# A two-layer transformer kernel: the first layer's opening written out per engine, and products of the identity ahead of the first scores

## The diff under test

The anchors of the work done once, the place of the feed-forward tiles and the shared first pairs are replaced: every engine gets a list for the opening, written out task by task (it covers pairs 0 and 1 and begins pair 2), and the list of one pair follows, leaving out what has been done. The feed-forward takes one tile per pair, from pair 0 on. The scale of the input's quantisation is worked out before the second half of the latent is copied, and its spacing between the low parts of K and Q. Each quantisation has block columns of its own, and buffers are laid out in another order, so that the two weight matrices of the ternary feed-forward are made absolute in place. Fourteen products of the identity with itself stand before TensorE's list, and six products of ternary weights before the first turn of the row maxima in layer 1; no result of them is read.

```diff
-            blk = s0("blk", [P, 4, T // FP4_BLOCK])
+            blks = [s0(f"blk_{name}", [P, 4, n // FP4_BLOCK]) for name, n in (("x", T), ("gu", 6 * C), ("down", I))]
...
-            SETUP = {(("turned", 0, 0), ("copy", 0, 0)): ["bias0"], (("turned", 1, 1), ("copy", 1, 1)): ["bias1"],
...
-            TILE_AT = {(1, 0): 0, (2, 0): 1, (3, 0): 2, (4, 0): 3, (4, 1): 4, (5, 0): 5, (6, 0): 6, (7, 0): 7}
+            TENSOR_START = [
+                ("bias1",), ("scores", 0, 0), ("scores", 1, 0), ("w1",), ("K", 1, 0), ("turned", 0, 0), ("w2",), ("scores", 1, 1), ("bias0",), ("xq0",), ("K", 1, 1),
+                ("scores", 2, 0), ("w4",), ("xq1",), ("scores", 3, 0), ("turned", 1, 0), ("product", 0, 0), ("scores", 3, 1), ("turned", 1, 1), ("scores", 4, 0),
...
+            SCALAR_START = [
+                ("exp", 0, 0), ("w1",), ("bias1",), ("K", 1, 0), ("copy", 0, 0), ("w2",), ("exp", 1, 0), ("bias0",), ("xq0",), ("exp", 1, 1), ("w4",), ("xq1",),
...
+            VECTOR_START = [
+                ("K", 0, 0), ("K", 0, 1), ("spacing", 0), ("Q", 0, 0), ("Q", 0, 1), ("max", 0, 0), ("scale", 1), ("max", 1, 0), ("K", 1, 0), ("max", 1, 1),
+                ("spacing", 1), ("max", 2, 0), ("max", 3, 0), ("copy", 1, 0), ("copy", 1, 1), ("max", 3, 1), ("max", 4, 0), ("invert", 0, 0), ("K", 1, 1),
...
+            def all_tasks(start, each_pair):
+                yield from start
+                begun = set(start)
+                for it in range(2, PAIRS + 2):
+                    for kind, ahead, *rest in each_pair:
+                        pair = it + ahead
+                        if pair < PAIRS:
+                            task = (kind, TPB * pair + rest[0], rest[1]) if kind in ("scores", "turned", "product", "exp", "copy", "max") else (kind, pair, *rest)
+                            if task not in begun:
+                                yield task
...
-                for kind, *which in with_setup(TENSOR_PAIR, 0):
+                for n in range(14):
+                    nc.tensor.matmul(side[:, 0:P], ident[:, :], ident[:, :], start=True, stop=True)
+
+                for kind, *which in all_tasks(TENSOR_START, TENSOR_PAIR):
...
-                for kind, dst in (("xn", xnT), ("lat", latT)):
+                def copied(kind, dst):
                     filled(dve, (kind, 1))
                     frees(nc.vector.tensor_copy(dst[:, BANK:T], at_slot((kind, 1))[:, 0:BANK]), (kind, 1))
+                copied("xn", xnT)
+                dve.wait_ge(xn0_set, 2)
+                fp4_scale(dve, quants[0][0], quant_cols[0], fq_dve, 0)
+                copied("lat", latT)
...
                 for t in range(1, QT):
                     down(t)
+                for n in range(6):
+                    nc.tensor.matmul(misc[:, 0:P], W2T[:, 0, :], W1T[:, 0:P], start=True, stop=True)
                 nm_transpose(0)
```

More of the change, by code:

```diff
@@ L173, in two_layers @@
             s1 = lambda name, shape, dt=F32: sb(name, shape, dt, first)
+            w4_raw = s1("w4_raw", [P, 4, C])
+            W1_raw = s1("W1_raw", [P, F])
+            W2_raw = s1("W2_raw", [P, F])
+            wgu_raw = s1("wgu_raw", [P, 6, C])
+            wd_raw = s1("wd_raw", [P, I])
             xn_tok = s1("xn_tok", [P, TILES, C])
@@ L176, in two_layers @@
             fp_e = s1("fp_e", [P, T])
[L177 to L181, removed]
             first.close()
@@ L263, in two_layers @@
-            TILE_AT = {(1, 0): 0, (2, 0): 1, (3, 0): 2, (4, 0): 3, (4, 1): 4, (5, 0): 5, (6, 0): 6, (7, 0): 7}
-            TENSOR_PAIR = [
[L267 to L274, removed]
@@ L275, in two_layers @@
-            SCALAR_PAIR = [
[L276 to L280, removed]
@@ L281, in two_layers @@
-            VECTOR_PAIR = [
[L282 to L287, removed]
@@ L289, in every_pair @@
-            def every_pair(table):
-                for it in range(-1, PAIRS + 2):
-                    for kind, ahead, *rest in table:
-                        pair = it + ahead
[L294 to L311, removed]
+            TENSOR_START = [
+                ("bias1",), ("scores", 0, 0), ("scores", 1, 0), ("w1",), ("K", 1, 0), ("turned", 0, 0), ("w2",), ("scores", 1, 1), ("bias0",), ("xq0",), ("K", 1, 1),
+                ("scores", 2, 0), ("w4",), ("xq1",), ("scores", 3, 0), ("turned", 1, 0), ("product", 0, 0), ("scores", 3, 1), ("turned", 1, 1), ("scores", 4, 0),
+                ("gate",), ("product", 1, 0), ("product", 1, 1), ("up",), ("turned", 2, 0), ("scores", 5, 0), ("turned", 3, 0), ("Q", 1, 0), ("V", 1, 0),
+                ("scores", 5, 1), ("r", 0, 0), ("product", 2, 0), ("product", 3, 0), ("turned", 3, 1), ("scores", 6, 0), ("turned", 4, 0), ("Q", 1, 1),
+                ("turned", 5, 0), ("product", 3, 1), ("tile gate", 0), ("scores", 7, 0), ("scores", 7, 1), ("tile up", 0), ("out", 0, 0), ("V", 1, 1),
+                ("scores", 8, 0), ("scores", 9, 0), ("down",), ("turned", 5, 1), ("product", 4, 0), ("product", 5, 0), ("product", 5, 1), ("turned", 6, 0),
+                ("scores", 9, 1), ("abs",), ("K", 2, 0), ("turned", 7, 0), ("product", 6, 0), ("scores", 10, 0), ("r", 0, 1), ("tile hidden", 0), ("K", 2, 1),
+                ("turned", 7, 1), ("turned", 8, 0), ("scores", 11, 0), ("turned", 9, 0), ("product", 7, 0), ("product", 7, 1), ("tile down", 0), ("scores", 11, 1),
+                ("turned", 9, 1), ("Q", 2, 0), ("scores", 12, 0), ("tile up", 1), ("turned", 10, 0), ("scores", 13, 0), ("turned", 11, 0)]
@@ new lines, in two_layers @@
+            SCALAR_START = [
+                ("exp", 0, 0), ("w1",), ("bias1",), ("K", 1, 0), ("copy", 0, 0), ("w2",), ("exp", 1, 0), ("bias0",), ("xq0",), ("exp", 1, 1), ("w4",), ("xq1",),
+                ("exp", 2, 0), ("copy", 1, 0), ("exp", 3, 0), ("K", 1, 1), ("copy", 1, 1), ("exp", 3, 1), ("gate",), ("up",), ("copy", 2, 0), ("exp", 4, 0),
+                ("copy", 3, 0), ("Q", 1, 0), ("exp", 5, 0), ("r", 0, 0), ("V", 1, 0), ("tables", 11), ("tables", 4), ("copy", 3, 1), ("exp", 5, 1), ("copy", 4, 0),
+                ("Q", 1, 1), ("exp", 6, 0), ("copy", 5, 0), ("tile gate", 0), ("exp", 7, 0), ("exp", 7, 1), ("tile up", 0), ("V", 1, 1), ("tables", 1), ("copy", 5, 1),
+                ("down",), ("exp", 8, 0), ("copy", 6, 0), ("exp", 9, 0), ("abs",), ("K", 2, 0), ("copy", 7, 0), ("exp", 9, 1), ("r", 0, 1), ("tile hidden", 0),
+                ("copy", 7, 1), ("copy", 8, 0), ("K", 2, 1), ("exp", 10, 0), ("copy", 9, 0), ("exp", 11, 0), ("copy", 9, 1), ("exp", 11, 1), ("Q", 2, 0),
+                ("tile up", 1), ("copy", 10, 0), ("exp", 12, 0), ("copy", 11, 0), ("exp", 13, 0), ("V", 2, 0), ("tile gate", 1), ("Q", 2, 1), ("exp", 13, 1),
+                ("copy", 11, 1), ("exp", 14, 0), ("r", 1, 0), ("copy", 12, 0), ("exp", 15, 0), ("copy", 13, 0), ("exp", 15, 1), ("exp", 16, 0), ("copy", 13, 1),
+                ("V", 2, 1), ("copy", 14, 0), ("K", 3, 0), ("exp", 17, 0), ("exp", 17, 1), ("copy", 15, 0), ("K", 3, 1), ("tile hidden", 1), ("r", 1, 1),
+                ("exp", 18, 0), ("copy", 15, 1), ("copy", 16, 0), ("exp", 19, 0), ("copy", 17, 0), ("Q", 3, 0)]
@@ new lines, in two_layers @@
+            VECTOR_START = [
+                ("K", 0, 0), ("K", 0, 1), ("spacing", 0), ("Q", 0, 0), ("Q", 0, 1), ("max", 0, 0), ("scale", 1), ("max", 1, 0), ("K", 1, 0), ("max", 1, 1),
+                ("spacing", 1), ("max", 2, 0), ("max", 3, 0), ("copy", 1, 0), ("copy", 1, 1), ("max", 3, 1), ("max", 4, 0), ("invert", 0, 0), ("K", 1, 1),
+                ("copy", 3, 0), ("max", 5, 0), ("scale", 2), ("Q", 1, 0), ("max", 5, 1), ("copy", 3, 1), ("max", 6, 0), ("spacing", 2), ("copy", 5, 0), ("Q", 1, 1),
+                ("normalise", 0, 0), ("max", 7, 0), ("max", 7, 1), ("hidden step", 0, 1), ("max", 8, 0), ("invert", 0, 1), ("copy", 5, 1), ("max", 9, 0),
+                ("hidden step", 0, 2), ("out", 0, 0), ("hidden step", 0, 3), ("max", 9, 1), ("copy", 7, 0), ("K", 2, 0), ("max", 10, 0), ("copy", 7, 1), ("tables", 3),
+                ("copy", 9, 0), ("max", 11, 0), ("K", 2, 1), ("tile down", 0), ("max", 11, 1), ("normalise", 0, 1), ("copy", 9, 1), ("max", 12, 0), ("Q", 2, 0),
+                ("tables", 15), ("tables", 13), ("copy", 11, 0), ("max", 13, 0), ("max", 13, 1), ("max", 14, 0), ("copy", 11, 1), ("invert", 1, 0), ("Q", 2, 1),
+                ("hidden step", 1, 1), ("max", 15, 0), ("normalise", 1, 0), ("out", 0, 1), ("max", 15, 1), ("copy", 13, 0), ("out", 1, 0), ("max", 16, 0),
+                ("hidden step", 1, 2), ("copy", 13, 1), ("hidden step", 1, 3), ("max", 17, 0), ("max", 17, 1)]
@@ new lines, in two_layers @@
+            TENSOR_PAIR = [
+                ("Q", 0, 1), ("scores", -1, 5, 1), ("V", 0, 0), ("tile gate", -1), ("scores", -1, 6, 0), ("turned", -1, 3, 1), ("product", -1, 0, 0),
+                ("product", -1, 1, 0), ("product", -1, 1, 1), ("product", -1, 2, 0), ("product", -1, 3, 0), ("product", -1, 3, 1), ("r", -1, 0), ("scores", -1, 7, 0),
```

(49 more changed lines are left out.)

## What the kernel has to compute

```python
x = L0_attn_x                                   # (4, 1024, 128)
xn = layernorm(x)
# layer 0: latent attention (16 heads of 64, causal) beside an FP4 feed-forward
kv = (xn @ w_kv_down) @ w_kv_up;  q = xn @ w_q
att = softmax(where(causal, q @ k.T * 64**-0.5, -inf))
ffn: g = fp4(xn) @ fp4(w_gate).T;  u = fp4(xn) @ fp4(w_up).T      # inner size 352
     fp4(silu(g) * u) @ fp4(w_down).T
x = x + (att @ v) @ w_out + ffn
# layer 1: attention with a relative-position bias (16 heads of 8)
# beside a feed-forward with ternary W1 and W2 (inner size 512)
x = x + attn1(layernorm(x)) + ffn1(layernorm(x))
# fp4(t): in blocks of 16, scale = max|t| / 6, each value rounded to the FP4 grid
```

## The kernel as it stood

| what | value |
|---|---|
| time before | 523.36 us, median of 3 runs (522.35 to 526.87) |
| the profiled execution | 523.72 us; span of its slowest core 521.9 us (cores 515.2 to 521.9) |
| TensorE (PE) busy | 468.4 us, 90% of the span |
| VectorE (DVE) / ScalarE (ACT) / GpSimd (POOL) busy | 345.8 (66%) / 316.8 (61%) / 101.0 us (19%) |
| mean granted TensorE clock of the cores | 0.946 to 0.970 |

### One profiled run, no edit

One profiled execution on the slowest core, in us unless ns is written; L12 is line 12 of the kernel. 1 busy time (PEld: TensorE's weight loads), 2 busy tenths in 40 slices (PEclk: granted clock), 3 DMA queues, 4 the chain that ended last, 5 costly groups with the idle time before them and its releaser, 6 DMA issues. The chain is left out here.

```text
span 521.9 us, 9356 instructions; the slowest of 8 cores (515.2 to 521.9 us)
## 1 busy us (share of the span) xinstructions
PE 468.4 (90%) x3665; PEld 332.0 (64%) x3665; DVE 345.8 (66%) x531; ACT 316.8 (61%) x626; POOL 101.0 (19%) x110
## 2 busy tenths in 40 slices
PE   1668777898999999999999999988896999999995
PEld 1344565677788888787788798777444535444442
DVE  3558854577778687778978776764896455877400
ACT  1546475676777767767767766644431346656673
POOL 1013244012014415212222012041560000000000
PEclk9968998999999999999999999998998569999997
DMA  7623000230300300300300300296595000000000
GB/s 219 170 23 83 1 0 1 40 94 0 83 2 1 82 2 1 82 2 1 82 1 7 76 2 2 35 200 151 107 175 68 0 1 2 1 2 1 1 1 20
DMA packets 25550, 23.76 MB, mean 46 GB/s; under 512 B 11320, under 2 KB 21468, under 8 KB 25380
## 3 DMA queue, kind: packets, MB, share of 16 engines
q1 hardware_dynamic: 25396, 23.07, 20.3%
q10 hardware_dynamic: 112, 0.10, 0.1%
HBM read 12.44 MB, written 2.30 MB: 28 GB/s over the span
## 5 line engine op out<-in xcount | busy, mean ns | idle before, releaser
L791 ACT ACTIVATE prob<-slot,negmax 128x1024 f32<-128x1024 f32 (+7 forms) x128 | 94.2, 740 | 37.4 <-DVE negmax L948 19.0
L634 PE MATMUL slot<-k_st,q_st 128*128 128x512 f32 (+3 forms) x384 | 110.7, 408 | 4.1 <-DMA k_st<-k_st 3.9
L946 DVE TENSOR_REDUCE negmax<-slot 128x1 f32<-128x1024 f32 (+3 forms) x64 | 65.4, 1022 | 46.1 <-PE slot L636 45.2
L1753 DVE TENSOR_REDUCE nm_half<-slot 128x2 f32<-128x1024 f32 x64 | 75.1, 1220 | 29.9 <-PE slot L1451 19.9
L1698 ACT ACTIVATE pT<-slot 128x1024 f32<-128x1024 f32 x64 | 63.6, 1025 | 46.2 <-PE slot L1485 42.7
L650 PE MATMUL slot<-ident,prob 128*128 128x128 f32 x576 | 80.7, 276 | 2.5 <-ACT probT L803 1.9
L634 PEld LDWEIGHTS slot<-k_st,q_st 128*128 128x128 f32 x384 | 65.8, 198 | 26.3 <-issue 13.9
L803 ACT ACTIVATE probT<-slot 128x512 f32<-128x512 f32 (+2 forms) x112 | 58.9, 541 | 38.3 <-PE slot L650 37.9
L667 PE MATMUL yspace<-probT,v_sb 128*64 128x128 f32 x1152 | 71.4, 278 | 2.6 <-DVE probT L958 2.6
L667 PEld LDWEIGHTS yspace<-probT,v_sb 128*64 128x64 f32 x1152 | 63.3, 138 | 7.5 <-issue 4.0
L650 PEld LDWEIGHTS slot<-ident,prob 128*128 128x128 f32 x576 | 62.7, 142 | 7.9 <-issue 3.8
(11 more groups left out here) (235 smaller groups left out, 643.0 us busy)
## 6 DMA issues: line engine op xcount, KB each, us to landing
k_st<-k_st SPq DMA_DIRECT2D x32, 256.0 KB, 3.8
band<-x_vals SPq DMA_DIRECT2D x1, 2048.0 KB, 18.7
band<-x_vals SPq DMA_DIRECT2D x1, 1792.0 KB, 21.2
wkv_all<-in_L_attn_w_kv_up_dram SPq DMA_DIRECT2D x1, 1024.0 KB, 10.0
ks_all<-k_rows SPq DMA_DIRECT2D x4, 256.0 KB, 8.4
k_rows<-k_out SPq DMA_DIRECT2D x2, 384.0 KB
q_rows<-q_out SPq DMA_DIRECT2D x3, 192.0 KB
x_tok<-in_L_attn_x_dram SPq DMA_DIRECT2D x2, 256.0 KB, 4.5
```

The lines of the kernel that those rows point to most:

```text
L634: nc.tensor.matmul(ps[:, base + o:base + o + m], q_st[it % 2][a][:, i * P:(i + 1) * P], k_st[it % 2][a][r][:, o:o + m], start=(r == 0), st ...
L791: op = nc.scalar.activation(prob_at(k)[:, a, 0:w], at_slot(task)[:, base:base + w], ACT.Exp, bias=negmax[:, pos, a:a + 1], accum_out=sums[ ...
L946: nc.vector.tensor_reduce(negmax[:, pos, a:a + 1], at_slot(task)[:, 0:w], AX.X, ALU.max, negate=True).then_inc(neg_ready, 1)
L1753: freeing(nc.vector.tensor_reduce(nm_half[:, h, :, p * QT + i], ring(("m", z, u))[:, :].rearrange("p (a t) -> p a t", t=BANK), AX.X, ALU.m ...
```

## Measured

Run time went down by 5.6%.

The changed kernel takes 494.12 us (median; 492.87 to 498.23), the kernel before 524.12 us in the same comparison. The ratio is 0.9437, 95% interval 0.9366 to 0.9508: 5.6%, or about 29.5 us, faster. The forecast was 510 us, 501 to 519.

A forecast was written before the change was run, and what follows sets the result against it. The prediction took TensorE's order, not its work, to bound the first layer's opening: 523.4 us less about 13 (10 to 12 idle, 2 clock, 0 to 1 layer 1) is 510 us, 501 to 519 in 8 of 10 cases.

The forecast's parts named there:

- what bound the opening: First layer's opening, 25.6 to 106 us: TensorE held by its order, not its work, 18.5 of 80 us idle.
- 10 to 12 of the 18.5 us: First layer's opening: the part of TensorE's idle time counted as removed; transposes, quantisation and copies moved, not saved.
- 2 of clock: Up to 46 us: low granted clock costs about 5 us; 14 products before the first scores give 2 us back.
- 0 to 1 of layer 1: Layer 1: six products lie in a pause of 0.71 us; 0 to 1 us gained.
- Their length: Pause of 3.91 us before the first scores: the 14 products fill 1.9 us at full clock.
- The rival that was named: Opening: VectorE's quantisation precedes Q's low part, TensorE waits at new places, clock low; about 524 us; within 1%: 0.14.

## Afterwards

### Why the prediction was right in its direction and wrong in its size

**The main cause.** The new order of the opening removes TensorE's waits there. The change with none of the added products, which is this order with the buffers and the places of the feed-forward tiles that go with it, brings 497.7 us (ratio to before 0.952); the whole change has 494.1, the kernel before 524. It shortens the way from the first scores to the first product of layer 1 from 334.9 to 308.3 us on the mean of the cores. On one core, followed in both traces, TensorE's idle time on this way falls from 24.36 to 4.95 us, and its busy time by 7.7 us; by an estimate from its busy time and granted clock in windows of 1 us, about 6 of that is the clock.

**Right: what bound the opening.** The prediction said that TensorE was held by its order and not by its work, with 18.5 us idle in the 80 us behind the first scores, and that the other engines had room. In the trace after, the first 52.7 us have 0.22 us idle, and the rest up to the tail is full. TensorE stood 4.14 us at the second pair's K while VectorE worked through maxima and 2.2 us of quantisation ahead of the step that frees the bank. The Trainium skill, in "PSUM — Partial Sum Buffer", section "Engine vs sequencer instructions", says that the queues of ScalarE, VectorE and GpSimd are strict first in, first out, and that products complete in program order. The trace agrees: in those 4.14 us neither VectorE nor TensorE took a later instruction first. With only that quantisation moved ahead, the wait was 2.02 us and the kernel took 519.2 us (ratio 0.9897). With the two halves of K put next to each other again in the changed kernel, the spans of the cores were 4 to 5 us longer on the mean of two executions. This was the longest wait of the opening, and the only one that was tried by itself. The later ones, 13.6 us behind copies of turned probabilities, are gone as well; which placement removed which was not tried.

**Wrong: the share of the idle time that goes.** The step that failed is the term "10 to 12 of the 18.5 us". It left over a third of the idle time standing, on the only ground that transposes, quantisation and copies are moved and not saved, without naming a wait that had to stay. But moved work costs TensorE nothing where it waits for none of it, and the middle of the same kernel ran TensorE 226 of 228 us with VectorE busy 77% of the time. After, VectorE is at 82% in the opening, and 18.2 of the 18.5 us are gone. With this term right, the same sum (523.4 less 18.2, 2 of clock and 0 to 1 of layer 1) gives about 503 us; the clock made up most of the rest.

**Too small: the clock.** The prediction put the cost of the low clock at about 5 us behind the first scores, counted 2 of them back, and gave these to the 14 products. Busy time on the way through the first layer fell by 8.7 us on the core followed; 0.8 of it is a bias table that now lies ahead of the first scores. The clock is about 7: TensorE's busy time in windows of 1 us, times what the granted clock lacked of full, adds up to 8.8 us before and 1.7 after (an estimate). Most of it came with the order: without any products the same sum is 2.7 us, and the clock in the 20 us behind the first scores is 0.87 on the mean of the cores, against 0.69 before and 0.98 with them. In the new order the 14 products add 1.8 us on this way, near the 2 that were counted, and nothing that the time shows; put into the old kernel they gain nothing in the time (ratio 1.0028, 0.9988 to 1.0069), as TensorE stops again 3.28 us at the second pair's K and the clock falls there. Their length was misread: 1.9 us was forecast and they take 3.29, as the row that the figure came from counts two instructions to a product. So that their gain came out near the forecast is in part luck.

**Too small, and not settled: layer 1.** It was counted at 0 to 1 us. From the first scores that wait for the turned maxima to the end the cores take 114.1 us on the mean, against 118.0 before. With the 6 products taken out it is 117.0, with the 6 and the 14 out 119.2, and with only the 14 out 115.4. That points to the 6 products and to 3 to 4 us, but the cores of one run differ by more: 110.0 to 123.4 us without the 6. The times with and without them overlap, and the spans averaged over the cores and executions differ by 0.4 us (489.1 and 488.7).

**The rival that was named**, new waits at which the time stays near 524 us, did not come: on the slowest core (core 5) no wait above 0.3 us is left between the first scores and the tail of the first layer.

### What to carry to other kernels

Where an engine is full in the middle of a kernel and has idle time at its opening under the same work, count the whole of the idle time as removable, less the waits that can be named as staying (the copy ahead of the first scores and the tail stayed here, and lay outside the 18.5 us). Look at what the releasing engine does just before it releases: between two tasks that share a one-bank ring there must stand as much other work as the way over the other engines takes (here 5.0 us of work stood there, and the wait of 4.14 us was gone). Do not expect filling one pause to hold the clock when another follows: here 14 products ahead of the first scores were worth nothing in the time with a pause of 3.28 us behind them.

### What the runs showed of the hardware beyond that

The granted clock is either full or half, and when it changes differs between cores that run the same program. On one core of the kernel before it was 0.50 from the first scores at 25.59 to 31 us, 0.61 in the one microsecond in which it rose, and 1.00 from 32 to 34. In the changed kernel the way from the first waiting scores of layer 1 to the end took 110.0 us on the core whose clock stayed at 1.00 for the first 20 us, and 116.9 us on one with 0.67. Without the products it was 122.9 us on a core at 0.52. As the time is that of the slowest core, a gain on the mean of the cores need not show in it: the 14 products put into the old kernel took 1.7 us off the mean of the cores' spans and nothing off the time. The Trainium skill, in "TensorE: Matmul & The Clock Gate", section "What's actually happening", says that the clock has two states, 1.2 and 2.4 GHz, and that the number of products that run in the lower one differs from run to run. The rows agree with the first: the same two instructions of the first scores took 0.44 us at the full clock and 0.69 at the half. For the second they show a spread between cores, as the clock of the same 20 us was 0.66 to 1.00 over those of one run; no kernel here has a second trace.

Six of the eight cores of the changed kernel had a clock of 1.00 in the 20 us behind the first scores, after the 14 products. The two others, at 0.91, were those that waited longest for the copy behind the products, 1.45 and 1.75 us; the six waited 0.98 us at most.
